# The batch loop of an edge sum written out: 25 batches in straight code instead of a two-batch loop on each engine

### Which function is being tuned?

```python
def _spmm(edge_index, edge_weight, x, n):
    dst, src = (edge_index[0], edge_index[1])
    msg = edge_weight[:, None] * x[src]
    return jax.ops.segment_sum(msg, dst, num_segments=n)
...
    xn = _layernorm(x, axis=-1)
    x = x + _L0_gnn_ref(xn, edge_weight, L0_gnn_weight, L0_gnn_bias, edge_index, 2) + _L0_mix_ref(xn[None], L0_mix_w_qkv, L0_mix_w_out, L0_mix_b_out)[0]
    x = x + _L0_ffn_ref(_layernorm(x, axis=-1)[None], L0_ffn_router_w, L0_ffn_w1, L0_ffn_b1, L0_ffn_w2, L0_ffn_b2)[0]
```

### Which lines change?

`over_batches` no longer issues a loop instruction: its body is called 25 times with constant batch numbers, on VectorE, ScalarE and TensorE alike. The work inside a batch, its order and its waits are the same.

```diff
--- before.py
+++ after.py
@@ -763,14 +763,8 @@
         def srcs(k):
             return min(2, TILES - 2 * k)
 
-        def over_batches(eng, body):
-
-            body(0, 0, 0, 2)
-            body(1, 1, 0, 2)
-            with eng.Fori(1, BATCHES // 2 - 1) as i:
-                for s in range(2):
-                    body(i * 2 + s, s, i, 2)
-            for g in range(BATCHES // 2 * 2 - 2, BATCHES):
+        def over_batches(body):
+            for g in range(BATCHES):
                 body(g, g % 2, g // 2, min(2, BATCHES - 1 - g))
 
         with nc.Block() as block:
@@ -924,7 +918,7 @@
                                 low_hot(g + 2, s, 0)
                             if k == STEPS - 1:
                                 high_hot(g + 2, s, 0)
-                over_batches(dve, body)
+                over_batches(body)
 
             @block.scalar
             def _(act):
@@ -975,7 +969,7 @@
                                 convert(g + 2)
                             if k == TURN_STEP:
                                 keep_digits(g + 2, s)
-                over_batches(act, body)
+                over_batches(body)
 
             @block.tensor
             def _(pe):
@@ -1066,7 +1060,7 @@
                         if ahead >= 2 and k == TURN_STEP:
                             pe.wait_ge(a_kept, (g + 1) * UNITS + 2 * (TURN_STEP // 3) - 1)
                             turn_digits(g + 2)
-                over_batches(pe, body)
+                over_batches(body)
 
         left_over(nc, sem, acc=acc, found=found, node=node, start_f=start_f, area=a_more, records=records, feat_rows=feat_rows,
                   start_rows=start_rows, bank=bank)
```

### What does the profiler show before the change?

The page is one execution under the profiler, slowest core; times in us unless marked ns, Lnnn a source line. Parts: engine busy times, 40 slices in busy tenths (PEclk is TensorE's granted clock), DMA queues, the critical chain, the costliest instruction groups (busy, mean ns, idle before and its releaser), DMA issues. The chain is left out here.

```text
span 2537.4 us, 67480 instructions
## 1 busy us (share of the span) xinstructions
PE 2271.5 (90%) x26460; PEld 2025.2 (80%) x26460; DVE 1975.6 (78%) x3235; ACT 1057.3 (42%) x2204; POOL 371.9 (15%) x396
## 2 busy tenths in 40 slices
PE   6999999999999999999999999999999985599882
PEld 3556679888888888889888888888888885599882
DVE  8766488888888888888888888888888867644455
ACT  4654324444333434344343334343444426355441
POOL 7260000000000000000000000000000004467332
PEclk9999999999999999999999999999999995599896
DMA  6112400111111111101111111111101403254555
GB/s 159 9 49 86 140 20 5 47 47 47 47 47 44 47 47 46 46 21 33 47 47 47 47 45 45 47 47 47 29 20 44 111 18 110 85 159 156 173 163 199
DMA packets 122106, 169.44 MB, mean 67 GB/s; under 512 B 10350, under 2 KB 97924, under 8 KB 121820
## 3 DMA queue, kind: packets, MB, share of 16 engines
q1 hardware_dynamic: 106044, 129.10, 17.9%
q0 software_dynamic: 15776, 36.02, 4.9%
HBM read 62.17 MB, written 102.90 MB: 65 GB/s over the span
## 5 line engine op out<-in xcount | busy, mean ns | idle before, releaser
L1024 PE MATMUL bank<-feat,a_high 128*128 128x256 f32 x4900 | 865.9, 301 | 70.9 <-DVE a_low L854 59.6
L1024 PEld LDWEIGHTS bank<-feat,a_high 128*128 128x128 f32 x4900 | 691.8, 197 | 96.8 <-DVE a_low L854 81.5
L854 DVE TENSOR_TENSOR a_low<-bank,a_high 128x512 fp32r<-128x512 f32 x625 | 420.3, 676 | 178.3 <-ACT a_high L953 174.4
L953 ACT CAST a_high<-bank 128x512 fp32r<-128x512 f32 x625 | 366.4, 590 | 342.0 <-PE bank L1011 341.9
L1024 PE MATMUL bank<-feat,a_low 128*128 128x256 f32 x2450 | 503.4, 288 | 0.0
L863 DVE TENSOR_TENSOR acc<-acc,bank 128x512 f32<-128x512 f32 x625 | 418.0, 669 | 64.9 <-PE bank L1024 60.6
L1024 PEld LDWEIGHTS bank<-feat,a_low 128*128 128x128 f32 x2450 | 391.1, 197 | 0.0
L845 DVE TENSOR_TENSOR hot_hi<-hot_a,hot_b 128x1664 f32<-128x1664 f32 x200 | 377.0, 1885 | 0.0
L999 PE MATMUL bank<-hot_hi,hot_lo 64*64 64x98 f32 x12800 | 361.7, 251 | 1.4 <-ACT digits L938 0.8
L945 ACT COPY a_more<-bank 128x392 f32<-128x392 f32 x416 | 181.9, 489 | 356.4 <-PE bank L999 356.4
L999 PEld LDWEIGHTS bank<-hot_hi,hot_lo 64*64 64x64 f32 x12800 | 285.0, 133 | 56.2 <-issue 5.4
(11 more groups left out here) (256 smaller groups left out, 2493.8 us busy)
## 6 DMA issues: line engine op xcount, KB each, us to landing
dispatched<-blank SPq DMA_DIRECT2D x26, 2080.0 KB, 12.6
rows<-dispatched SPq DMA_DIRECT2D x114, 130.0 KB
feat<-feat_rows SPq DMA_DIRECT2D x25, 512.0 KB, 4.4
feat_rows<-feat_out SPq DMA_DIRECT2D x24, 512.0 KB, 2.8
later_rows<-results SPq DMA_DIRECT2D x18, 640.0 KB, 6.0
out<-acc SPq DMA_DIRECT2D x9, 640.0 KB
acc<-in_x SPq DMA_DIRECT2D x2, 2048.0 KB, 18.5
later_rows<-in_w SPq DMA_DIRECT2D x16, 256.0 KB, 3.6
```

The source lines that it names most:

```text
L854: nc.vector.tensor_tensor(a_low[:, slot, :, 0:w, :].rearrange("p u t (e l) -> p (t e) u l", e=2), ab[slot][:, 0:w * 2 * P].rearrange("p (h ...
L953: nc.scalar.copy(a_high[:, slot, :, 0:w, :].rearrange("p u t (e l) -> p (t e) u l", e=2), ab[slot][:, 0:w * 2 * P].rearrange("p (h u l) -> ...
L1024: last = nc.tensor.matmul(ob[slot][:, t * D:(t + 1) * D], a[:, slot, u, t, :], feat[:, s, u, h, :], start=m == 0, stop=m == len(products) - 1)
```

### How fast was the old version?

| what | value |
|---|---|
| median of 3 runs | 2539.61 us (2538.53 to 2542.07) |
| the profiled execution | 2539.09 us, span 2537.4 us |
| granted TensorE clock, mean | 0.939 of full speed |
| PE busy | 2271.5 us (90%), 26460 matmuls |
| DVE busy | 1975.6 us (78%) |
| ACT busy | 1057.3 us (42%) |
| instruction fetch (queue q8) | 241 packets, 3.95 MB |

### What happened to the run time?

Faster: a run takes 0.88% less time than it did.

The changed kernel takes 2519.25 us (median of 3 runs, 2513.78 to 2519.79) against 2539.61 us before: ratio 0.9912, 95% interval 0.9888 to 0.9935, so faster by 20.4 us. The profiled execution took 2519.79 us, its span is 2518.1 us.

What follows compares the result with a forecast made beforehand. TensorE was taken to set the pace of the 25 batches, so only its jumps back could be gained: 24.9 us from comparing whole batches, raised to 25.6 us for the clock, giving 2514 us, range 2508 to 2520 us.

Steps and rivals of the forecast that it cites:

- added for the clock: Stretch at the lower clock after each TensorE jump: part of it goes too, moving the gain from 24.9 to 25.6 us.
- comparison of batches: Batches 2 to 22 took 1389.29 us; at 68.22 us each, as straight batch 1, 1364.4 us: 24.9 us less.
- TensorE's jump back over two batches of code: TensorE's loop over the batches: only the cost of jumping back can be gained, 2.8 us per jump.
- Pauses are not worth their length: Late first transposes at nine jumps, 27.0 us idle: not all saved, as first multiplies wait 2.5 to 2.6 us without jumps.
- Other engines' jumps and the register arithmetic hide behind TensorE: In the batch loop, jumps of engines other than TensorE and register arithmetic are hidden by TensorE; no gain counted for them.
- The way to slower: Straight code fetched some 3 us late per batch in 20 batches: 60 us lost, 25 gained, about 2575 us; slower 0.02.

### Why was the prediction right, and where it missed?

The prediction was 2514 us with a range of 2508 to 2520 us; measured were 2519.25 us, and 2515.97 us when the straight kernel was run again beside the kernel before at 2539.92 us. The first figure lies 0.75 us inside the upper edge, with a gain of 20.4 us where 25.6 us were forecast. These 5.2 us are three terms: 0.7 us that the prediction added for the clock, 0.8 us by which its comparison of batches came out too high, and 3.7 us in the part of the kernel behind the batches.

**The main cause: TensorE's jump back over two batches of code.** With a loop of two batches per round TensorE jumps back nine times, over some 3,600 instructions (18,161 matmuls and 18,161 weight loads in 10 rounds). At each jump it stood idle for 2.7 to 3.4 us ahead of the next transposes, with no other engine to blame. Straight code has none of these pauses, and the 20 formerly looped batches took 1365.2 instead of 1389.3 us. With TensorE alone written out they took 1365.6 us, so its loop is behind nearly all of the 24.1 us; with TensorE alone looping they took 1382.9 us, with all nine pauses. The time also follows the number of jumps: 24.1 us above straight code with nine, 13.0 with four, 4.6 with one, which is 2.5 to 2.8 us per jump and about 2 us that do not depend on the jumps.

**What the jump costs is the far target.** Nine places with three jumps each over a few instructions left the 20 batches at 1365.2 us and held TensorE for only 1.2 us per place. Every one of the nine pauses of the looped kernel holds one 16 KB instruction packet; the places of the short jumps hold none. On this the Trainium skill, page Runtime: NRT & Kernel Launch, section Instruction fetch mechanics, says that instructions are fetched ahead in sequence only, and that a taken branch to a target outside a window of two pages has to wait for a DMA fetch. The traces agree; the price of it here, 2.7 to 3.4 us of idle time, is the measured one. The packets belong to TensorE's loop: the whole kernel moved 241 of them with nine jumps of TensorE, whether the other engines looped or not, 231 with four jumps, 225 with one, and 220 in each of the four kernels in which TensorE made no far jump. Their place in time fits too. In the looped kernel the DMA view puts the packet 0.1 to 0.7 us behind the start of the pause, and the transposes start 2.6 to 3.0 us behind the packet; the two longest pauses, 3.43 and 3.26 us, are the two in which it came 0.7 us late. But the transfer itself is only about 1 us (an estimate: 1.7% of 16 engines over 3.4 us is 0.92 us). What fills the rest of the pause is not in the trace, so that all of it is the fetch is inferred from the packet and from the short jumps.

**Pauses are not worth their length: right.** The prediction did not count the 27.0 us of nine pauses but compared whole batches, because the first multiply of a batch waits about 2.6 us even without a jump. The two traces show why. Ahead of that multiply VectorE makes a one-hot tile of 1.9 us before it comes to the low part that the multiply needs. In the straight kernel it goes from one to the other without a pause, and ScalarE's rounding of the turned blocks, which the low part also needs, is over by 784.66 + 1.07 = 785.73 us, 1.2 us before VectorE is ready at 786.89. So TensorE's transposes have more than a microsecond to spare; the 1.2 us of the short jumps vanished in it whole. With the far jump VectorE is done with its tile first and waits 2.07 us for the chain from the late transposes. VectorE's timeline before, at the jump to batch 6:

```profile
789.31 1.89 DVE L845 TENSOR_TENSOR hot_hi<-hot_a,hot_b 128x1664 f32<-128x1664 f32 x1
793.27 1.29 DVE L854 TENSOR_TENSOR a_low<-bank,a_high 128x512 fp32r<-128x512 f32 x2 [2.07 <-ACT a_high L953]
```

and after, with ScalarE's rounding:

```profile
784.66 1.07 ACT L947 CAST a_high<-bank 128x512 fp32r<-128x512 f32 x2 [0.74 <-PE bank L1005]
```

```profile
785.09 1.88 DVE L839 TENSOR_TENSOR hot_hi<-hot_a,hot_b 128x1664 f32<-128x1664 f32 x1
786.89 1.28 DVE L848 TENSOR_TENSOR a_low<-bank,a_high 128x512 fp32r<-128x512 f32 x2
```

From multiply to multiply the nine jumps took 5.70 us on average and the straight boundary takes 3.93: about 1.8 us of each 3 us pause reached the path, 15.9 of the 24.1 us. The prediction had also taken 2.35 us from one boundary; that figure ends at the first multiply behind the jump and leaves out what the next batch loses. Its 24.9 us for all 20 batches holds that loss. It was 0.8 us too high because it put a straight batch at 68.22 us, the length of the written-out batch 1, where straight code took 68.26 us.

**The clock: right in kind, counted twice.** The nine batches behind a jump took 68.97 us on average where straight ones take 68.26 us: 0.7 us each, 6.4 us in all, lost mostly in a longer stretch at the lower of the clock's two levels. A boundary and the 6.8 us behind its first multiply, before with the jump (stretch: us, busy time and count of PE, PEld, DVE, ACT and POOL, granted clock, DMA share, GB/s):

```profile
1344.40:1350.50 6.10, 2.32 (x14) 1.71 (x14) 4.49 (x6) 1.86 (x4) 0.00 (x0) 0.87 0.65 215
1350.50:1357.30 6.80, 6.79 (x61) 6.53 (x62) 3.81 (x6) 0.59 (x1) 0.00 (x0) 0.61 0.83 201
```

and after:

```profile
1329.30:1333.80 4.50, 1.88 (x15) 1.64 (x15) 4.50 (x6) 1.75 (x4) 0.00 (x0) 1.00 0.54 131
1333.80:1340.60 6.80, 6.80 (x69) 6.54 (x70) 4.61 (x6) 1.46 (x4) 0.00 (x0) 0.75 1.09 287
```

After the jump the clock was down before the batch began (0.87) and stayed down longer (0.61), so TensorE got through 61 matmuls in 6.8 us of busy time instead of 69. This boundary is one of the clearer ones. In the 6.8 us behind the nine jumps the granted clock was between 0.55 and 0.79, 0.65 on average, and the two batches with 0.76 and 0.79 took only 68.3 and 68.1 us; at boundaries without a jump it was 0.75 to 0.78. But the prediction added 0.7 us for this on top of the 24.9 us from comparing whole batches, which contained it already. The 24.9 us against the 24.1 us measured is the good figure; the addition went the wrong way.

**"Other engines' jumps and the register arithmetic hide behind TensorE": wrong as long as TensorE loops.** With VectorE and ScalarE written out and TensorE looping, the 20 batches took 6.4 us less than with all three looping, a quarter of the gain (ratio 0.9972, 0.9962 to 0.9981). With TensorE straight, the same two loops cost 0.35 us. So the step holds once TensorE no longer jumps and fails before. Where the 6.4 us lie is visible: the nine batches that end in TensorE's jump took 70.2 us with all three looping against 69.8 us with TensorE alone (3.2 us in all), the nine behind a jump 69.0 against 68.7 us (2.8 us), and the first and the last looped batch 0.2 us less each. From the first transposes behind a jump to the first multiply it took 2.21 or 2.22 us at seven of the nine jumps with all three looping, and 2.05 or 2.06 us at six of nine with TensorE alone, so the chain through ScalarE and VectorE is one place where their loops cost time. Part of the 2.8 us can be chance, as the granted clock behind the jumps was 0.65 and 0.68. Batches without any jump took 68.40 us where all three engines looped against 68.26 us in straight code. Whether these shares are register arithmetic or something else that a looped batch carries was not separated. The total was not hurt, since the comparison of whole batches contained this share as well.

**Where the other 4 us of the first measurement went.** The batches gave 24.1 us, the first medians 20.4 us. The part behind the batches, the same code in all kernels, took anything from 499.3 to 505.8 us in eight profiled executions, in no order that follows the loop: 505.3 and 501.7 us for the same straight kernel, 505.8 us with TensorE looping. The looped kernel's own 499.3 us, the lowest, is a single execution. Measured again, the gain was 24 us, as much as the batches gave.

**The way to slower did not come.** The prediction gave a small chance to straight code that is fetched too slowly and holds TensorE up by some 3 us per batch. In straight code batches 2 to 22 took 68.25 to 68.27 us each.

### What carries over to other kernels?

Look for a regular wait with no engine behind it ("issue") once per round of a hardware loop; if an instruction packet lies in each, the engine that sets the pace is paying for a far jump, and writing out that engine's queue alone, or putting more work in a round, buys it back roughly in proportion to the jumps removed. Take the price from whole periods with and without a jump in the same trace, not from the length of the pause: here a pause of 3.0 us came with 2.7 us of time per jump, 1.8 us on the path and most of the rest at the lower clock (2.5 us once the 2 us are taken off that looped batches cost without a jump). What such a comparison of periods gives already holds the clock and the other engines, so nothing is to be added to it.

### What was not expected of the hardware?

Three jumps back over a few instructions with four increments held TensorE's queue for 1.2 us, one jump over two batches for about 3 us. One jump over ten batches held it for 3.1 us and jumps over four batches for 2.9 to 3.2 us, so past two batches the distance made no difference that these runs show.

The clock did not answer alike to the same wait. In the straight kernel's first profiled execution the clock stayed at 1.00 over the start of batch 1, and that batch took 66.72 us; from batch 2 on it fell at every boundary, and batches took 68.26 us with the same wait of 2.62 us. In the second profiled execution that batch, too, took 68.27 us. So the fall of the clock at a boundary cost 1.5 us per batch here, by this one batch that escaped it; why it did is open. Stretches around the starts of batches 1, 2 and 3, the first execution (the 66 matmuls of the first hold 30 short ones of the one-hot tiles, which in the other two begin only behind the stretch):

```profile
444.20:452.00 7.80, 5.18 (x66) 4.83 (x68) 6.59 (x9) 1.66 (x3) 0.00 (x0) 1.00 0.85 227
510.93:518.00 7.07, 4.44 (x28) 4.23 (x27) 5.07 (x7) 1.11 (x3) 0.00 (x0) 0.80 0.79 225
579.19:587.00 7.81, 5.19 (x32) 4.98 (x31) 5.81 (x7) 1.66 (x3) 0.00 (x0) 0.78 0.89 237
```
